# Second attention: the residual added on VectorE instead of in the projection's products, and the maxima moved out of the value products

### What is the reference?

```python
def xattn(x, context, w_qkv, w_proj, b_proj):      # 16 heads of 16 channels
    q, k, v = split_heads(x @ w_qkv.T)
    extra_k, extra_v = split_heads(context)
    k = concatenate([extra_k, k], axis=2)          # 77 + 256 = 333 keys
    v = concatenate([extra_v, v], axis=2)
    attn = softmax(einsum('bhnd,bhmd->bhnm', q * scale, k))
    out = einsum('bhnm,bhmd->bhnd', attn, v)
    return merge_heads(out) @ w_proj.T + b_proj

x = layernorm(x + attn(x, ...))
x = layernorm(x + xattn(x, ctx, ...))              # the second attention
x = layernorm(x + ffn(x, ...))                     # top 2 of 8 experts
```

### What does the change do?

In the second attention alone the projection opens its bank with its own first product, and the product of the residual with the identity is gone. VectorE reads the bank and the residual, adds them into a new tile `total` in SBUF, and statistics and normalisation read this tile. In TensorE's order the maxima that stood between the key chunks of a value unit now stand one before and two behind the unit, and those between the projection's products one before and one behind them; one maximum is moved from behind the turning of x to behind the ranks. VectorE's list is set to these places.

```diff
@@ -371,6 +371,7 @@
         shift = sb("shift", [P, 2, TT])
         xn = sb("xn", [P, 2, TT, CX if cross else C])
         xnT = sb("xnT", [P, KT, N])
+        total = sb("total", [P, TT, C]) if cross else None
         const, identb, maskb, eps = kept["const"], kept["identb"], kept["maskb"], kept["eps"]
         ident = const[:, IDENT:IDENT + P]
         if cross:
@@ -422,7 +423,7 @@
         tl_filled, tl_drained = sem("tl_filled"), sem("tl_drained")
         pv_filled, pv_drained, on_ready = sem("pv_filled"), sem("pv_drained"), sem("on_ready")
         nmp_ready, nm_filled, nm_drained = sem("nmp_ready"), sem("nm_filled"), sem("nm_drained")
-        op_filled, resid_ready = sem("op_filled"), sem("resid_ready")
+        op_filled, resid_ready, total_ready = sem("op_filled"), sem("resid_ready"), sem("total_ready")
         stats_ready, rstd_ready, xn_ready = sem("stats_ready"), sem("rstd_ready"), sem("xn_ready")
         shift_ready = sem("shift_ready")
         tr_filled, tr_drained = sem("tr_filled"), sem("tr_drained")
@@ -531,7 +532,7 @@
                 if more or behind:
                     sp.wait_ge(pv_filled, st.s * UNITS + UNITS)
                     alone(sp)
-                    sp.wait_ge(op_filled, st.s + 1)
+                    sp.wait_ge(total_ready if cross else op_filled, st.s + 1)
                     alone(sp)
                 if more:
                     load_rest(sp, hbm, kept, cross, st.s + 2, st.par)
@@ -648,17 +649,18 @@
 
                 if a == 0:
                     if t == 0:
-                        pe.wait_ge(resid_ready, st.s + 1)
-
                         if cross:
                             pe.wait_ge(nm_drained, st.s + 2 if st.before(B - 1) else B)
+                        else:
+                            pe.wait_ge(resid_ready, st.s + 1)
                         if st.since(1):
                             pe.wait_ge(rk_drained if cross else v_drained, st.s)
-                    nc.tensor.matmul(m0[:, t * C:(t + 1) * C], ident, resid[:, st.par, t], start=True, stop=False)
+                    if not cross:
+                        nc.tensor.matmul(m0[:, t * C:(t + 1) * C], ident, resid[:, st.par, t], start=True, stop=False)
                 if t == 0:
                     pe.wait_ge(on_ready, st.s * PAIRS + (a + 1))
                 last = nc.tensor.matmul(m0[:, t * C:(t + 1) * C], on[:, a, t * P:(t + 1) * P], wp[:, a],
-                                        start=False, stop=(a == PAIRS - 1))
+                                        start=(cross and a == 0), stop=(a == PAIRS - 1))
                 if t == TT - 1 and a == PAIRS - 1:
                     last.then_inc(op_filled, 1)
 
@@ -735,10 +737,15 @@
 
                 def weigh_between(st, g):
 
+                    if cross:
+                        more_maxima()
                     for c in range(chunks):
                         weigh(st, g, c)
-                        if c < 2:
+                        if not cross:
                             more_maxima()
+                    if cross:
+                        more_maxima()
+                        more_maxima()
 
                 def more_maxima():
                     nonlocal n
@@ -753,17 +760,19 @@
                     if cross:
                         scores_context(st, pair)
                     if pair == 0:
+                        if cross:
+                            more_maxima()
                         for t in range(TT):
                             for a in range(PAIRS):
                                 tail(project, st, t, a)
-                                if cross:
-                                    more_maxima()
-                                    if a == 0:
-                                        more_maxima()
+                        if cross:
+                            more_maxima()
                     if pair == 2:
                         weigh_between(st, 0)
                     if pair == 4:
-                        then(tail, turn_x, st)
+                        tail(turn_x, st)
+                        if not cross:
+                            more_maxima()
                         weigh_between(st, 1)
                         then(tail, logits if cross else project_q, st)
                     if pair == 5 and not cross:
@@ -775,7 +784,7 @@
                     if st.before(B - 1):
                         turn_maxima(nxt)
                     weigh_between(st, 2)
-                    tail(ranks, st)
+                    then(tail, ranks, st)
                     weigh_between(st, 3)
                 else:
                     tail(project_v, st)
@@ -860,7 +869,7 @@
                     if cross:
                         act.wait_ge(scattered[st.par], st.half * 64)
                 for t in range(TT):
-                    last = nc.scalar.activation(xn[:, st.par, t, 0:C], m0[:, t * C:(t + 1) * C], ACT.Identity,
+                    last = nc.scalar.activation(xn[:, st.par, t, 0:C], total[:, t] if cross else m0[:, t * C:(t + 1) * C], ACT.Identity,
                                                 bias=shift[:, st.par, t:t + 1], scale=newton[:, st.par, t:t + 1])
                 last.then_inc(xn_ready, 1)
 
@@ -941,11 +950,20 @@
                     alone(dve)
                 nc.vector.transpose(on[:, g // 2], joined[:]).then_inc(on_ready, 1)
 
+            def add_residual(st):
+                dve.wait_ge(resid_ready, st.s + 1)
+                if st.since(1):
+                    dve.wait_ge(xn_ready, st.s)
+                dve.wait_ge(op_filled, st.s + 1)
+                nc.vector.tensor_tensor(total[:].rearrange("p t n -> p (t n)"), m0[:],
+                                        resid[:, st.par].rearrange("p t n -> p (t n)"), ALU.add
+                                        ).then_inc(total_ready, 1)
+
             def statistics(st):
-                dve.wait_ge(op_filled, st.s + 1)
+                dve.wait_ge(total_ready if cross else op_filled, st.s + 1)
                 alone(dve)
                 for t in range(TT):
-                    last = nc.vector.bn_stats(stats[:, t], m0[:, t * C:(t + 1) * C])
+                    last = nc.vector.bn_stats(stats[:, t], total[:, t] if cross else m0[:, t * C:(t + 1) * C])
                 chain.mark(last)
 
             def collect(st):
@@ -1113,17 +1131,17 @@
 
 
                 if cross:
-                    due = [(8, tail, statistics, st), (9, tail, collect, st),
-                           (11, tail, refine, st, 0), (12, tail, refine, st, 1), (13, tail, refine, st, 2),
-                           (14, tail, refine, st, 3), (14, tail, refine, st, 4),
-                           (15, turn_out, st, 0), (16, invert, st, 0), (17, divide, st, 0),
-                           (22, tail, choose, st, 0), (23, tail, choose, st, 1), (24, tail, choose, st, 2),
-                           (25, tail, choose, st, 3), (26, tail, choose, st, 4), (26, tail, choose, st, 5),
-                           (26, turn_out, st, 1), (27, invert, st, 1), (28, divide, st, 1), (28, turn_back, st, 1),
-                           (30, turn_out, st, 2), (30, tail, assign, st, 0), (30, invert, st, 2),
-                           (30, tail, assign, st, 1), (31, divide, st, 2), (31, tail, assign, st, 2),
-                           (32, tail, assign, st, 3), (32, tail, weights, st, 0), (32, tail, assign, st, 4),
-                           (32, tail, weights, st, 1), (32, tail, weights, st, 2)]
+                    due = [(3, tail, add_residual, st), (4, tail, statistics, st), (5, tail, collect, st),
+                           (7, tail, refine, st, 0), (8, tail, refine, st, 1), (9, tail, refine, st, 2),
+                           (10, tail, refine, st, 3), (10, tail, refine, st, 4), (10, turn_out, st, 0),
+                           (11, invert, st, 0), (12, divide, st, 0),
+                           (16, turn_out, st, 1), (17, invert, st, 1), (18, divide, st, 1), (18, turn_back, st, 1),
+                           (20, tail, choose, st, 0), (21, tail, choose, st, 1), (22, tail, choose, st, 2),
+                           (23, tail, choose, st, 3), (24, tail, choose, st, 4), (25, tail, choose, st, 5),
+                           (26, turn_out, st, 2), (27, invert, st, 2), (28, divide, st, 2),
+                           (29, tail, assign, st, 0), (30, tail, assign, st, 1), (30, tail, weights, st, 0),
+                           (31, tail, assign, st, 2), (32, tail, weights, st, 1), (32, tail, assign, st, 3),
+                           (32, tail, weights, st, 2), (32, tail, assign, st, 4)]
                 else:
                     due = [(2, tail, statistics, st), (3, tail, collect, st),
                            (6, tail, refine, st, 0), (7, tail, refine, st, 1), (8, tail, refine, st, 2),
@@ -1149,6 +1167,8 @@
             if cross:
                 for piece in (turn_out, invert, divide, turn_back):
                     piece(last, UNITS - 1)
+            if cross:
+                add_residual(last)
```

### Where does the old version spend its time?

One profiled execution on the slowest core, in us unless ns is written; L12 is line 12 of the kernel. 1 busy time (PEld: TensorE's weight loads), 2 busy tenths in 40 slices (PEclk: granted clock), 3 DMA queues, 4 the chain that ended last, 5 costly groups with the idle time before them and its releaser, 6 DMA issues. The chain is left out here.

```text
span 1706.1 us, 39506 instructions
## 1 busy us (share of the span) xinstructions
PE 1536.9 (90%) x12700; PEld 1237.4 (73%) x12700; DVE 1075.9 (63%) x2637; ACT 842.5 (49%) x1646; POOL 817.9 (48%) x898
## 2 busy tenths in 40 slices
PE   6867999999969999999998399999999999999990
PEld 5755777777734444444445299999999999999990
DVE  2445666666546777877875477576666657576654
ACT  3442444444414545545555256555555556555545
POOL 2000222222310121222212288989989898989970
PEclk9996999999977989999999699999999999999995
DMA  8995788788732654544442356667575666666535
GB/s 214 235 230 113 156 168 170 166 165 164 176 94 59 179 125 110 136 111 127 124 105 74 122 201 224 208 203 228 187 235 183 234 195 217 214 202 229 186 111 203
DMA packets 199616, 289.15 MB, mean 169 GB/s; under 512 B 33968, under 2 KB 170368, under 8 KB 184576
## 3 DMA queue, kind: packets, MB, share of 16 engines
q1 hardware_dynamic: 183408, 267.19, 55.7%
q0 software_dynamic: 14304, 18.75, 5.3%
q10 hardware_dynamic: 1840, 2.41, 0.5%
HBM read 218.06 MB, written 69.43 MB: 169 GB/s over the span
## 5 line engine op out<-in xcount | busy, mean ns | idle before, releaser
L910 DVE TENSOR_REDUCE c_nm<-c_sm 128x1 f32<-128x333 f32 x512 | 242.2, 490 | 81.5 <-PE c_sm L564 78.0
L1487 POOL TENSOR_TENSOR e_wd<-wd_raw,e_wd 128x512 fp32r<-128x512 f32 x156 | 241.2, 1546 | 12.7
L1432 DVE TENSOR_TENSOR e_h<-e_u,e_silu 128x512 f32<-128x512 f32 x156 | 106.3, 682 | 213.9 <-PE e_u L1342 213.9
L811 ACT ACTIVATE c_pm<-c_st 128x512 f32<-128x512 f32 x256 | 139.7, 599 | 200.5 <-PE c_st L586 199.8
L1412 DVE TENSOR_TENSOR e_gu_lo<-gu_raw,e_gu_hi 128x1024 fp32r<-128x1024 f32 x156 | 193.0, 1238 | 29.2 <-ACT e_gu_hi L1370 24.5
L1370 ACT CAST e_gu_hi<-gu_raw 128x1024 fp32r<-128x1024 f32 x156 | 163.1, 1047 | 80.7 <-PE e_u L1342 62.5
L1473 POOL DMA_INDIRECT scratch_sum<-e_y,e_home x78 | 163.1, 2091 | 44.2 <-issue 25.7
L1355 PE MATMUL e_y<-e_wd,e_h_hi 128*128 128x256 f32 x624 | 179.6, 288 | 0.0
L1340 PE MATMUL e_g<-e_x_hi,e_gu_hi 128*128 128x256 f32 x624 | 175.3, 281 | 1.4 <-DVE e_x_lo L1417 1.4
L1357 PE MATMUL e_y<-e_wd,e_h_lo 128*128 128x256 f32 x624 | 176.3, 283 | 0.0
L1342 PE MATMUL e_g<-e_x_hi,e_gu_lo 128*128 128x256 f32 x624 | 175.1, 281 | 0.0
(11 more groups left out here) (199 smaller groups left out, 3986.9 us busy)
## 6 DMA issues: line engine op xcount, KB each, us to landing
gu_raw<-in_wg SPq DMA_DIRECT2D x39, 1024.0 KB, 7.0
gu_raw<-in_wu SPq DMA_DIRECT2D x39, 1024.0 KB, 9.7
wd_raw<-in_wd SPq DMA_DIRECT2D x39, 1024.0 KB, 4.9
qs<-scratch_q SPq DMA_DIRECT2D x64, 192.0 KB, 3.0
e_xs<-scratch_xs SPq DMA_DIRECT2D x39, 260.0 KB, 8.6
qs<-scratch_q SPq DMA_DIRECT2D x64, 128.0 KB, 3.0
va<-scratch_v SPq DMA_DIRECT2D x32, 256.0 KB, 5.2
ks<-scratch_k SPq DMA_DIRECT2D x32, 249.8 KB, 3.9
```

Source lines behind the costliest of these rows:

```text
L811: nc.scalar.activation(pm[:, g % 2, h % HU], st_bank[e][:, 0:wide], ACT.Exp, scale=SCALE).then_inc(st_drained, 1)
L910: nc.vector.reduce_max(nm[:, st.par, n // TT, n % TT:n % TT + 1], sm_bank[n % sms][:, 0:NK], AX.X, negate=True).then_inc(sm_drained, 1)
L1487: nc.gpsimd.tensor_tensor(wd[:, st.par, cut, 1], wd_raw[:, cut], wd[:, st.par, cut, 0], ALU.subtract).then_inc(wd_split, 1)
```

### How fast was the old version?

| what | value |
|---|---|
| time, median of 3 runs | 1711.47 us (1707.71 to 1716.16) |
| the profiled execution, its own time | 1707.94 us |
| span of the profiled execution | 1706.1 us |
| second attention, first to last maximum of it | 497.6 to 915.1 us |
| one step, by the start of the maximum behind the router's products (700.25, then 726.79 us) | 26.54 us |
| stretch 700 to 800 us: TensorE, VectorE, ScalarE, GpSimd busy | 93.06, 80.58, 52.63, 25.19 us |
| granted TensorE clock, 700 to 800 us | 1.00 of full speed |

### Faster or slower?

Change in run time: +2.2%.

| | time, median | ratio to before, 95% interval |
|---|---|---|
| before | 1709.59 us (1706.57 to 1716.16) | |
| after | 1748.88 us (1746.47 to 1751.14) | 1.0224 (1.0189 to 1.0259) |

A forecast was written before the change was run, and what follows sets the result against it. TensorE's saving of 2.0 us a step was to turn mostly into waiting for VectorE: less 1.4 for the projection's wait and 0.3 for the addition, 0.3 us saved, over 16 steps 5 us: 1706 us, range 1688 to 1725.

The forecast's parts named there:

- What TensorE saves: Second attention, TensorE: 2.0 us a step, from residual products 0.87, maxima inside value units 0.8, projection some 0.3.
- that of the maxima inside the value units: Eight maxima inside value units, 0.24 us each, estimated at 0.14 beside other bf16 products: 0.8 us saved.
- The longer wait of the projection: Value output 4.1 instead of about 3.0 us after the unit's end; TensorE's wait 0.8 to about 2.2, 1.4 us lost.
- The step that failed first: Moving the maxima: counted as TensorE savings, VectorE's later output and 0.3 us for the addition; no wait for GpSimd counted.
- The second step that failed: Projection's wait growing from 0.8 to about 2.2 us was counted as 1.4 us lost, with no clock term.
- The way to the other side that was named: VectorE idles during a unit, then finds three maxima and the addition: 1 us more a step, 1727 us; slower: chance 0.28.

The follow-up runs named there:

- The addition alone: Against the kernel before: residual added on VectorE, its products gone, TensorE's maxima order and VectorE's list as before, addition ahead of statistics; 1712.82 us, 1.0024.

### Why was the prediction wrong?

It forecast 1706 us, 0.3 us a step saved; the change made the kernel 2.24% slower, 1748.88 against 1709.59 us.

**What TensorE saves: right, even low.** It said 2.0 us a step, by the two residual products gone and the maxima out of the fp32 products. The addition alone took 14.2 us of busy time from TensorE over 16 steps, the 0.87 us a step that were forecast for the residual. With both of the longer waits taken away the changed kernel had 40.3 us less of it than before, 2.5 us a step, at about the clock of before. One term was too small, that of the maxima inside the value units: it was put at 0.2 us a unit, and by the starts in the timelines a unit with its two maxima went from 2.30 us to about 1.76 (1.46 for the unit, 0.15 for each maximum behind it).

**The longer wait of the projection: right in length.** It said that TensorE would wait about 2.2 us instead of 0.8 for the value output, since two maxima and the routing work now come ahead of VectorE's turning. In 10 of 14 steps of the changed kernel the wait is 1.9 to 2.4 us.

**The step that failed first: it looked for the price of moving the maxima only in TensorE's and VectorE's time, and not at what the last of them releases.** The 24th of a step's 32 maxima is the last of the next sequence; GpSimd then splits that sequence's maxima into three bf16 planes, 1.2 us, and TensorE turns them. Before, four maxima stood between that one and the turning; the change left one. The forecast's sum has no term for this, and so put it at nothing. TensorE now waits 1.4 to 1.5 us for GpSimd in every steady step, 24.3 us in all where it had been 2.2. This is the main cause of the measured loss: with the changed kernel as it is, but three more maxima made a step earlier, that wait was 2.2 us again and the time 1707.79 us, 0.9992 (0.9973 to 1.0011) of runs of before taken beside it (median 1709.28 us). The moved residual is not the cause: with it alone the kernel took 1712.82 us, 1.0024 (1.0004 to 1.0044) of the same runs.

**The second step that failed: a wait was priced at its length.** Behind the waits the granted clock falls to 1.2 GHz for a while. In 8 of the 13 steps from 569 to 933 us the value unit behind GpSimd's wait took 2.64 to 2.73 us instead of 1.47, and in 11 of the 14 from 541 us the projection took 2.1 to 2.7 us instead of 1.4. (In three of these 11 its own wait was only 0.7 us; there the clock had been at 0.50 since the wait for GpSimd 12 us earlier.) With useless products in the two waits the clock over the second attention rose from 0.86 to 0.97 and the time fell from 1748.88 to 1716.07 us. So the half clock, and not the length of the waits, is the larger part of what the changed kernel lost. Not all of these 33 us belong to the change, as the clock of before was 0.94 itself: a mean of 0.94 is 12% of the stretch at 1.2 GHz, so some 50 us before, by the same working 127 us after and 25 us with the useless products. In proportion some 25 of the 39 us are half clock that the change brought; this is an estimate. The Trainium skill, on the page "TensorE: Matmul & The Clock Gate", section "A second HAM failure mode: psum-queue depth-cycling", describes such a swing in another kernel: small idle times between groups of products, coming often enough, make the clock go back and forth between its two levels. The trace agrees, with 0.54 granted right behind a wait of 1.52 us and 1.00 one unit later.

**The way to the other side that was named, VectorE pacing the step by the addition and by maxima coming in bunches (1727 us), was there, but small.** The wait for maximum banks rose from 0.2 to 10.7 us in the changed kernel. It is the longest wait of the mended kernel, with more maxima made early and the last unit turned at once (27.0 us), and with the addition alone it rose to 14.4 us, as much as the 14.2 us that TensorE was spared.

Of the changed kernel's time, turning the last value unit at once took 17 us alone, making three more maxima a step earlier 41 us alone, and both together 62 us. How the two waits share the cost of the clock was not separated, as each changes what the other finds.

### What carries over to other kernels?

When pieces of work are moved in an in-order stream, count for each piece what it ends: here the one that mattered was the last maximum, with a chain over VectorE and GpSimd behind it that leads back to TensorE. Price a new wait of TensorE at its length plus the half clock that may follow it, and read the granted clock right behind existing waits of that length to see whether that happens. The trace of before had one: TensorE waited 1.95 us for keys, and right behind it ran at 1.2 GHz, with 0.50 granted from 592.3 to 605.8 us.

```profile
591.17 0.32 PE L564 MATMUL c_sm<-ks,qs 96*128 96x333 bf16 x1 [1.95 <-DMA ks<-scratch_k]
```

A change that loses can hold a gain: with its two longer waits mended, by one constant and by an earlier turning, this one took 1686.73 us, 0.988 (0.9839 to 0.9921) of runs of before taken beside it (median 1706.40 us).

### What did the runs show of the hardware?

In the changed kernel TensorE waited 1.4 to 2.4 us once or twice in a step of 28 to 32 us, and behind these waits its clock went to 1.2 GHz in most steps. With three more maxima made early only one such wait a step was left, that for the value output, 1.9 to 2.4 us, and the projection behind it took 2.2 to 2.7 us instead of 1.4 in 12 of 13 steps. 26 useless products of 128x256 bf16 a step, 0.11 us each, kept the clock up: work added, 33 us less. Not every such wait did it: in the changed kernel a wait of 1.48 us, up to 813.09 us, was followed by a unit of 1.46 us, and one of 2.35 us, up to 822.51 us, by a projection at full clock. In the kernel before, from 606 to 915 us, the projection waited 0.8 to 0.9 us a step, and the granted clock was 1.00 throughout.

Value products without a maximum between them took less time themselves: a unit takes 1.46 us at full clock, where it took 2.30 us before (704.45 to 706.75). By the distances between starts the two maxima inside it took 0.48 us of that, and the rest, 0.36 us, is in the value products. No run shows why.
